# Two mask products on two halves of the array, and another order at the handover to the experts

## The edit

In the row stage the mask operand `queryb` gets a second copy on partitions 64 to 127. The mask product of group 1 is issued first, from those rows, and that of group 0 behind it, from rows 0 to 63; the scores of group 1 wait for the first through the new semaphore `masked`. At the handover five things change place: the residual sum of the last pair goes behind its inverse root on GpSimd; the high part of the first expert's weights goes one step later on ScalarE, behind the features; the low parts of these weights and of the features go ahead of `h1` of the last pair on VectorE; on TensorE the first half of block 0's first layer goes one step earlier, ahead of the turn of block 1, and its other half follows in the next step.

```diff
-        self.queryb = sb("queryb", [NKV * HD, JQ, S], BF16)
+        self.queryb = sb("queryb", [P, JQ, S], BF16)
...
-            ch.step(v.tensor_copy(pr.queryb[:], pr.cst[0:NKV * HD, None, C_ID:C_ID + S].broadcast_to([NKV * HD, JQ, S])))
+            for half in (slice(0, P // 2), slice(P // 2, P)):
+                ch.step(v.tensor_copy(pr.queryb[half], pr.cst[half, None, C_ID + half.start:C_ID + half.start + S]
+                                      .broadcast_to([P // 2, JQ, S])))
...
+            def residual(i):
+
+                after(pool, dve_did["h1"], i, U2 - 1)
+                pool.wait_ge(x1_in, 16 * (i + 1))
+                g.tensor_tensor(res[:], h1[:, :, 0:D], x1[:], ALU.add).then_inc(pool_did["res"], 2)
+
...
-                    after(pool, dve_did["h1"], k - 2, U2 - 1)
-                    pool.wait_ge(x1_in, 16 * (k - 1))
-                    g.tensor_tensor(res[:], h1[:, :, 0:D], x1[:], ALU.add).then_inc(pool_did["res"], 2)
+                    if k - 2 < LAST:
+                        residual(k - 2)
...
                     g.tensor_tensor(rstd[:], spread[:], half[:], ALU.pow).then_inc(pool_did["rstd"], 2)
+                    if k - 2 == LAST:
+                        residual(LAST)
...
-                    for u in places:
+                    for u, rows in ((1, slice(KV1, P)), (0, slice(0, KV1))):
                         after(pe, dve_did["sub"], k - 1, u)
-                        t_.matmul(ps_s[u][:], pr.queryb[:].rearrange("p j s -> p (j s)"),
-                                  pr.causalb[0:KV1].rearrange("p t g s -> p (t g s)"),
-                                  start=True, stop=False, skip_group_check=True)
-                        if u == 0:
+                        mask = t_.matmul(ps_s[u][:], pr.queryb[rows].rearrange("p j s -> p (j s)"),
+                                         pr.causalb[rows].rearrange("p t g s -> p (t g s)"),
+                                         start=True, stop=False, skip_group_check=True)
+                        if u == 1:
+                            mask.then_inc(masked, 1)
+                    for u in places:
+                        if u == 1:
+                            pe.wait_ge(masked, k + 1)
+                        else:
                             after(pe, act_did["q"], k, U2 - 1)
                             after(pe, act_did["v"], k - 1, U2 - 1)
...
-                if k == I2 + 2:
-                    layer1(0, range(0, 1))
...
                 if k == I2 + 1:
+                    layer1(0, range(0, U2))
                     turn_block(1)
                 if k == I2 + 2:
-                    layer1(0, range(1, FC))
+                    layer1(0, range(U2, FC))
...
-                if k == I2 - 1:
-                    w1_high_part(0)
                 if k == I2:
                     for _ in features(0):
                         pass
+                    w1_high_part(0)
...
+                if k == I2 + 1:
+                    for c in range(PIECES):
+                        w1_rest(0, c)
+                    x_rest(0)
                 if score:
...
-                if k == I2 + 1:
-                    for c in range(PIECES):
-                        w1_rest(0, c)
-                    x_rest(0)
```

More of the change, by code:

```diff
@@ L1268, in rows_and_experts @@
         halved, heads_marked = sem("halved"), sem("heads_marked")
+        masked = sem("masked")
         group = lambda j, u: j * U2 + u
@@ L1541, in step @@
                     keys = kvd[k % 2]
-                    for u in places:
-                        after(pe, dve_did["sub"], k - 1, u)
-                        t_.matmul(ps_s[u][:], pr.queryb[:].rearrange("p j s -> p (j s)"),
-                                  pr.causalb[0:KV1].rearrange("p t g s -> p (t g s)"),
-                                  start=True, stop=False, skip_group_check=True)
-                        if u == 0:
+                    for u, rows in ((1, slice(KV1, P)), (0, slice(0, KV1))):
+                        after(pe, dve_did["sub"], k - 1, u)
+                        mask = t_.matmul(ps_s[u][:], pr.queryb[rows].rearrange("p j s -> p (j s)"),
[3 more added lines that the diff above has]
+                            mask.then_inc(masked, 1)
+                    for u in places:
+                        if u == 1:
+                            pe.wait_ge(masked, k + 1)
+                        else:
                             after(pe, act_did["q"], k, U2 - 1)
```

## The computation

```python
scores = jnp.einsum('bgqsd,bgtd->bgqst', qb, kb) * scale
scores = jnp.where(causal, scores, jnp.finfo(scores.dtype).min)
attn = jax.nn.softmax(scores, axis=-1)
ao = jnp.einsum('bgqst,bgtd->bgqsd', attn, vb)
...
h1 = hidden_states + proj
ln2 = _layer_norm(h1, ln2_weight, ln2_bias)
logits = x @ router_weight
top_p, top_i = jax.lax.top_k(probs, K)        # K = 2 of E = 8 experts
...
fc1 = jax.nn.gelu(jnp.einsum('ech,ehf->ecf', xt, moe_w1))
fc2 = jnp.einsum('ecf,efh->ech', fc1, moe_w2).reshape(T, H)
...
return h1 + moe_out.reshape(S, B, H)
```

## Baseline

| | |
|---|---|
| time, median of 3 runs | 1129.43 us (1128.58 to 1132.2) |
| profiled execution: its own time, its span | 1133.85 us, 1132.1 us |
| TensorE busy | 1078.6 us (95%) |
| VectorE busy | 841.3 us (74%) |
| ScalarE busy | 742.9 us (66%) |
| GpSimd busy | 519.4 us (46%) |
| mask products of the row stage (L1544) | 64, 24.7 us busy, 386 ns each |
| residual sum on GpSimd (L1457) | 32, 40.4 us busy, 1262 ns each |
| first layer of block 0 (L185, first product) | starts at 678.47 us |
| second layer of block 0 (L185, first product) | starts at 693.98 us |

### One profiled run, no edit

The page is one execution under the profiler, slowest core; times in us unless marked ns, Lnnn a source line. Parts: engine busy times, 40 slices in busy tenths (PEclk is TensorE's granted clock), DMA queues, the critical chain, the costliest instruction groups (busy, mean ns, idle before and its releaser), DMA issues. The chain is left out here.

```text
span 1132.1 us, 26388 instructions
## 1 busy us (share of the span) xinstructions
PE 1078.6 (95%) x8950; PEld 1007.3 (89%) x8952; DVE 841.3 (74%) x2207; ACT 742.9 (66%) x1578; POOL 519.4 (46%) x476
## 2 busy tenths in 40 slices
PE   7799999999999899999999969899999999999995
PEld 6699999999999679999998957789899999999995
DVE  5567777777776557888888858998777787778772
ACT  2366776776776547676766647667577777777751
POOL 0021221221221222377777746688855555654556
PEclk8899999999999989999999989999999999999998
DMA  8433443443331124466666664778687778776754
GB/s 295 139 119 98 141 136 118 140 137 117 120 118 61 59 58 107 122 187 187 181 180 178 181 202 162 170 195 238 152 223 187 193 176 211 195 190 168 190 125 56
DMA packets 150498, 175.88 MB, mean 155 GB/s; under 512 B 33724, under 2 KB 129628, under 8 KB 150364
## 3 DMA queue, kind: packets, MB, share of 16 engines
q1 hardware_dynamic: 123772, 139.95, 40.2%
q0 software_dynamic: 26592, 34.24, 16.0%
HBM read 104.05 MB, written 67.97 MB: 152 GB/s over the span
## 5 line engine op out<-in xcount | busy, mean ns | idle before, releaser
L1504 POOL DMA_INDIRECT out_rows<-y,row x142 | 235.9, 1661 | 156.4 <-DVE y L2162 73.3
L185 PE MATMUL gh<-w2h,hh 128*128 128x256 f32 x568 | 161.6, 284 | 4.1 <-issue 2.6
L187 PE MATMUL gh<-w2h,hl 128*128 128x256 f32 x568 | 161.2, 284 | 0.0
L186 PE MATMUL gh<-w2l,hh 128*128 128x256 f32 x568 | 161.2, 284 | 0.0
L1709 ACT ACTIVATE xh<-gs,ln 128x512 fp32r<-128x512 f32 (+1 forms) x78 | 53.5, 736 | 110.0 <-PE gs L193 110.0
L1475 POOL DMA_INDIRECT slot_rows<-kept,slot x104 | 107.0, 1029 | 29.4 <-issue 27.6
L185 PEld LDWEIGHTS gh<-w2h,hh 128*128 128x128 f32 x568 | 109.4, 193 | 6.2 <-issue 5.1
L186 PEld LDWEIGHTS gh<-w2l,hh 128*128 128x128 f32 x568 | 109.5, 193 | 1.0
L187 PEld LDWEIGHTS gh<-w2h,hl 128*128 128x128 f32 x568 | 109.4, 193 | 0.0
L975 POOL TENSOR_TENSOR layer_low<-whole,layer_high 128x528 fp32r<-128x528 f32 x32 | 41.5, 1316 | 122.0 <-ACT layer_high L895 122.0
L2055 DVE TENSOR_TENSOR hl<-h,hh 128x512 fp32r<-128x512 f32 (+1 forms) x156 | 91.3, 636 | 6.0 <-ACT h L1730 3.7
(11 more groups left out here) (380 smaller groups left out, 3776.1 us busy)
## 6 DMA issues: line engine op xcount, KB each, us to landing
w1e<-in_moe_w SPq DMA_DIRECT2D x39, 512.0 KB, 6.2
w2e<-in_moe_w SPq DMA_DIRECT2D x39, 512.0 KB
xr<-slot_rows SPq DMA_DIRECT2D x32, 532.0 KB, 5.7
x_rows<-x SPq DMA_DIRECT2D x32, 264.0 KB, 2.2
xg<-x_rows SPq DMA_DIRECT2D x32, 264.0 KB
xT<-in_xT SPq DMA_DIRECT2D x32, 256.0 KB, 2.7
x<-in_x SPq DMA_DIRECT2D x32, 256.0 KB, 3.0
x_rows<-x SPq DMA_DIRECT2D x32, 256.0 KB, 3.6
```

Of the source, the lines that this page charges most:

```text
L185: nc.tensor.matmul(out, at_a(ah), at_b(bh), start=first, stop=False, skip_group_check=True)
L186: nc.tensor.matmul(out, at_a(ah), at_b(bl), start=False, stop=False, skip_group_check=True)
L187: return nc.tensor.matmul(out, at_a(al), at_b(bh), start=False, stop=last, skip_group_check=True)
L1504: g.indirect_dma_start(out=out, out_offset=bass.IndirectOffsetOnAxis(ap=row[m % NR][:, t:t + 1], axis=0), in_=y[m % 2][:, t, :], in_offset ...
```

## Measured

The kernel now needs 0.72% less time.

The changed kernel takes 1124.16 us (median of 20 runs, 1122.76 to 1130.0) against 1131.8 us (20 runs) for the kernel before beside it. The ratio is 0.9928, with a 95% interval of 0.9914 to 0.9943: 8.1 us less (6.5 to 9.7). The profiled execution has a span of 1122.1 us, 10.0 us less than the one before.

A forecast was written before the change was run, and what follows sets the result against it. The prediction took TensorE to set the pace of the row stage. From 1129.4 us it took 6 us for the masks and 1.5 us for the handover, giving 1121.9 us, range 1118.0 to 1126.5.

The forecast's parts named there:

- TensorE sets the pace, so a slot taken from its queue is time taken from the kernel: Row stage: TensorE, busy 99.53 of 100 us, sets the pace as long as no other engine closes in.
- Two products on the two row halves run side by side: Row stage: with the second group's mask on rows 64 to 127, both masks share one slot, saving 0.23 us per step.
- Each of 32 steps is shorter by 0.23 us: Row stage: 7.4 us at most; 6 us counted, as the other engines' loop is only a little shorter than a step.
- 1.5 us at the handover: Handover: ScalarE's 2.53 us weight wait moves behind the features, first expert's products start some 6 us earlier; 1.5 us counted.
- Most of that head start turns into a wait: Handover: of some 6 us, most is lost as the second layer needs the split waiting for scattered rows until 690.97.
- the clock might pay: Handover: the new wait may cost clock; the stretch from 670 to 680, with its gaps, ran at 0.67.

The follow-up runs named there:

- the first comparison: The changed kernel, 20 runs, against the kernel before beside it, 20 runs: 1124.16 us against 1131.8 us, ratio 0.9928 (0.9914 to 0.9943).
- the second: The changed kernel unaltered, 12 runs on one chip beside the masks alone, against the kernel before: 1124.59 us, ratio 0.9939 (0.9913 to 0.9966).

## Afterwards

### Why the time came out inside the forecast, and which steps of it failed

The kernel went from 1131.8 to 1124.16 us (ratio 0.9928, interval 0.9914 to 0.9943), 8.1 us less where 7.5 had been forecast, as 6 us from the masks and 1.5 us from the handover. The time forecast, 1121.9 us in a range from 1118.0 to 1126.5, stood on a median of 1129.43 from three runs; the median of twenty was 2.4 us above that, about as much as the time is off. The main cause is the mask product on the other half of the array: with both masks on rows 0 to 63 and everything else as changed, the stretch from the fourth step of the row stage to its last mask takes 227.80 us, and with them on two halves 222.90, 4.9 us less. The order of the masks adds 1.3 us at the start of the stage. The handover, of which 1.5 us were expected, brought nothing that the timed runs can separate: 1124.59 us with both parts, 1124.36 with the masks alone, and with the handover alone 3.5 us less than before, in an interval from 7.5 us less to 0.3 us more.

**TensorE sets the pace, so a slot taken from its queue is time taken from the kernel.** Right for the ordinary steps. The mask and the first score behind it were 0.23 us apart before; the ordinary step went from 7.94 to 7.72 us, which is that slot.

**Two products on the two row halves run side by side.** Right. Both masks lie in one row of 0.39 us, as long as one alone, and the first score follows 0.23 us after the pair. The Trainium skill says so in "TensorE: Matmul & The Clock Gate", Part 3 (Packing small matmuls — row/col tiling): matmuls whose operands lie on different row groups of the array run concurrently. The trace agrees, with its 0.23 us for the pair against 0.44 when both stood on rows 0 to 63.

**"Each of 32 steps is shorter by 0.23 us", of which 6 of 7.4 us were counted.** This step failed in a quarter of the steps. Of the 28 steps from the fourth to the last mask, 21 went from 7.96 to 7.73 us on average, 0.23 us each. But the six with a rank product (every fourth step, in which TensorE also counts the rows chosen for each expert) took 8.57 to 8.60 us before and 8.57 to 8.66 after, and a seventh 8.95 and 8.97. Less than 7.4 us had been counted for the reason that VectorE, ScalarE and GpSimd hand the rows round a loop only a little shorter than a step. That loop, of variance, inverse root, scaling and projection, is what these seven steps wait for. In the changed kernel's step from 511.52 us it reads, line by line of the timeline:

```profile
512.76 0.28 POOL L1467 TENSOR_SCALAR spread<-mv 128x2 f32<-128x2 f32 x1 [0.86 <-DVE mv L2044]
...
513.18 0.72 POOL L1470 TENSOR_TENSOR rstd<-spread,half 128x2 f32<-128x2 f32 x1
...
514.06 0.15 DVE L2002 SCALAR_TENSOR_TENSOR shift<-mv,rstd 128x2 f32<-128x2 f32 x1
...
514.25 0.30 ACT L1794 ACTIVATE logits<-h,rstd 128x8 f32<-128x8 f32 x1 [2.85 <-DVE shift L2002]
...
515.63 0.56 ACT L1801 COPY aoT<-gv 128x512 f32<-128x512 f32 x1
...
516.24 2.05 PE L1608 MATMUL gh<-wproj,aoT 128*128 128x264 f32 x8 [0.37 <-ACT aoT L1801]
```

VectorE works on the routing between these steps, GpSimd waits 0.86 us for the variance, ScalarE 2.85 us for the shift, and TensorE at last 0.37 us for `aoT`. Before the change that last wait was 0.23 us in the corresponding step:

```profile
522.04 2.05 PE L1593 MATMUL gh<-wproj,aoT 128*128 128x264 f32 x8 [0.23 <-ACT aoT L1787]
```

The slot that the masks freed there went for the most part into this wait, and the step is as long as before. So the 28 steps gave 4.68 us instead of 28 times 0.23, which is 6.4. That the loop sets these steps is read from the waits; no run changed the loop.

**The start of the row stage was not in the sum.** It gave 1.3 us. Some executions have a stretch at the lower clock between 410 and 420 us; with the old masks, in one without it, the first three steps took 24.24 us; with the new order 22.6 to 23.0 us in the five executions that had none. It is the order, not the halves: with both masks on rows 0 to 63 it was 22.90 us. Nearly all of it, 1.2 us, comes in the first step. The second mask now goes out before a wait of 1.3 us for keys and values instead of behind it, where it held up the queue for 0.42 us. The larger part goes with the clock: behind that wait the first group's score products were 0.21 us apart, at a granted clock of 0.52, in both executions with the old masks, and 0.11 us apart, at 1.00, in all six with the new order. TensorE had been busy for 0.37 and 0.39 us of the 1.73 us before, and why the clock held in one case and not in the other is not shown. Together with the 4.68 us that makes 6.0, the forecast's number by another way; that the two meet is luck.

**"1.5 us at the handover."** This step failed in its size. It took ScalarE's wait of 2.53 us for the first expert's weights, seen in one trace, for a cost of the order in every execution. But the wait is paid only beyond what ScalarE would have spent waiting for VectorE's shift in any case, and the weights, 512 KB, landed anything from 5.1 to 8.2 us after their issue in eight executions. At their old place the projection behind them started 12.63 us after the last pair's mask when they took 5.1 or 6.2 us, 13.34 when they took 7.0 (wait of 1.92 us), and 13.93 when they took 7.8 (2.53 us). This last is the trace that the forecast was read from, an execution of 1133.85 us, slower than the median of either comparison. At the new place it was 12.62 or 12.63 in three executions, even with weights that took 8.0 us (in a fourth the rows of block 0 landed late, and it was 14.16). So the new order does remove the wait, and it is worth up to 1.3 us at the projection in an execution with late weights and nothing in another. The Trainium skill's "DMA: Bandwidth & Descriptors", Latency and other measured facts, gives HBM access as 0.2 us on average and 2 us at high load. The landings here differ by 3.1 us, more than these two figures do, and no run here shows whether load was the reason.

**"Most of that head start turns into a wait."** Right in the outcome, wrong in the wait. The first layer of block 0 started 23.48 us after the last mask, against 28.37 with the old handover and the new masks, 4.9 us earlier. Of this, 0.56 us were left at block 1's first layer (37.08 against 37.64) and 0.10 us at block 2's (52.34 against 52.44). The forecast had the second layer wait for the split on VectorE that waits for the scattered rows. In the changed kernel that split is through at 682.93 us, and the second layer starts at 684.43, right behind block 1's first layer, without a wait. What took the head start is VectorE's routing of the last batch, for which TensorE waited 2.97 us, and then 0.83 us for the low part of block 1's weights. The forecast also said that the clock might pay. Block 1's first products took 0.63 us at the lower level, 1.2 GHz, instead of 0.40 at 2.4 GHz (granted clock 0.50 from 677.03 to 680.61 us). But with the old handover and the new masks it was block 0's first products that ran so (0.51 from 668.96 to 672.00 us): the slow stretch moved, it did not come on top.

**What stays open.** The masks account for 6.0 us by the traces; the timed difference is 6.5 to 9.7 us in the first comparison and 3.8 to 9.8 in the second. Late weights in the old handover (up to 1.3 us, in two of three executions with it) may be the rest, but the times of the mask part with and without the new handover do not show it, and a microsecond either way is inside their intervals.

### What to carry to other kernels

Where a product uses 64 of the 128 rows and its neighbour in the queue does too, put one on each half: here the pair took 0.23 us of the queue instead of 0.44, and the step was shorter by as much wherever TensorE set its pace. Before multiplying by the number of steps, list the steps by period and ask of each kind which wait ends last; here a quarter of them did not get shorter. And a DMA wait seen in one trace is worth its length only if the engine would not have waited for something else there, and if it recurs in a second trace.

### What the runs showed of the hardware that was not expected

A stretch at half clock in the third step of the row stage comes in some executions and not in others of the same order of work. With the old masks the first three steps took 25.82 us in one execution and 24.24 in another; with the new ones 22.6 to 23.0 us in five and 25.28 in a sixth, where the granted clock stood at 0.50 from 410 to 415 us. The 25.28 and one of the five, 22.61, are of the same kernel, so two single traces of one kernel can differ there by 2.7 us, more than many changes bring. The clock also went with the order of two small products: with both masks ahead of a wait of 1.3 us it stood at 1.00 behind the wait in six executions, with one of them ahead at 0.52 in two. The score products of a group kept their spacing of 0.11 us in both kernels; in the ordinary steps the freed slot came off whole, with no loss to the semaphore that orders the second group's scores behind its mask.
